# Turned context blocks on ScalarE's DMA queue, block 1 turned on TensorE, seven even blocks loaded turned

### Which function is being tuned?

```python
x = x + xattn(layernorm(x), ctx_768, mask)      # the change acts here
x = x + attn(layernorm(x))                      # self-attention over the batch axis
x = x + ffn(layernorm(x))                       # ternary weights
# xattn, context (8, 2048, 384), 8 heads of 64:
q = (x @ W_q).reshape(b, n, 8, 64)
k = (context @ W_k).reshape(b, j, 8, 64)
v = (context @ W_v).reshape(b, j, 8, 64)
sim = einsum('bihd,bjhd->bhij', q, k) * scale   # masked with -max where mask is 0
out = einsum('bhij,bjhd->bihd', softmax(sim), v).reshape(b, n, 512) @ W_o + b_o
```

### What does the change do?

The turned loads after the first three move from SyncE's queue to ScalarE's, where the load that follows block s-1 in its buffer is issued in step s, after the copy of probabilities. Blocks 8 and 14 join the loaded ones. Block 1 leaves them: TensorE turns it between the two halves of the scores of block 0, into banks that are free then, with a low part at an address of its own; its context is loaded once and early. `LOADED` becomes 3, 5, 7, 8, 9, 11 to 17, 19, 21, 22, 23, 25, 26, 27, 29, 30, 31.

```diff
--- before.py
+++ after.py
@@ -95,6 +95,7 @@
 
         ctxT_hi = at("ctxT_hi", 0, 2, CK, QK, dt=F32R)
         ctxT_lo = at("ctxT_lo", 12, CK, QK, dt=F32R)
+        ctxT_first_lo = at("ctxT_first_lo", 84, CK, QK, dt=F32R)
         ctxT_raw = [at(f"ctxT_raw{i}", kib, CK, QK) for i, kib in enumerate((18, 24, 78))]
         ctxT_whole_lo = [at(f"ctxT_whole_lo{i}", kib, CK, QK, dt=F32R) for i, kib in enumerate((18, 24, 78))]
         ctx_raw = at("ctx_raw", 30, SLOTS, KT, CD)
@@ -198,8 +199,15 @@
         def quarter(s):
             return s // NQ, s % NQ
 
-        LOADED = sorted(list(range(1, STEPS, 2)) + [12, 16, 22, 26, 30])
+        LOADED = sorted(list(range(3, STEPS, 2)) + [8, 12, 14, 16, 22, 26, 30])
         TURNED_HERE = [n for n in range(STEPS) if n not in LOADED]
+        LATER_HERE = [n for n in TURNED_HERE if n != 1]
+
+        def turned_into(s, k):
+            return (pT_bank, u_bank, side_bank)[k] if s == 1 else ctxT_bank[k]
+
+        def turned_low_part(s):
+            return ctxT_first_lo if s == 1 else ctxT_lo
         TR = 3
 
         def high_part(n):
@@ -258,8 +266,6 @@
             def load_turned(n):
                 b, q = quarter(n)
                 i = LOADED.index(n)
-                if i >= TR:
-                    sp.wait_ge(score_ps, LOADED[i - TR] + 1)
                 sp.dma_start(ctxT_raw[i % TR][:], ctx_t[b, q].rearrange("p (k j) -> p k j", k=CK)).then_inc(ctxT_in[i % TR], 16)
 
             def load_mask(b):
@@ -284,21 +290,19 @@
                 sp.dma_start(wk_s[:, 2 * half:2 * half + 2], wk_t[half].rearrange("p (k n) -> p k n", k=2)).then_inc(wk_in[half], 16)
             load_ctx(0)
             sp.dma_start(mask_s[:, 0, 0:QK], mask[0, :, 0:QK]).then_inc(mask_first, 16)
-            load_turned(1)
+            load_ctx(1)
             load_ctx(2)
             sp.dma_start(mask_s[:, 0, QK:S], mask[0, :, QK:S]).then_inc(mask_in[0], 16)
-            load_turned(3)
+            load_turned(LOADED[0])
             sp.dma_start(onehot_f[0:QL, :], onehot_in).then_inc(const_in, 16)
             sp.dma_start(apart_f[0:QL, :], apart_in).then_inc(const_in, 16)
             sp.dma_start(bo_s[:], bo).then_inc(bo_in, 16)
             load_ctx(4)
+            load_turned(LOADED[1])
+            load_ctx(6)
             load_turned(LOADED[2])
-            load_ctx(6)
-            load_ctx(1)
             load_mask(1)
             for s in range(STEPS + 1):
-                if s in LOADED[:-TR]:
-                    load_turned(LOADED[LOADED.index(s) + TR])
                 for n in CONTEXT_ORDER[5:]:
                     if s == COMES_IN[n]:
                         load_ctx(n)
@@ -377,10 +381,13 @@
             def turn_context(s, k):
                 n = CK * TURNED_HERE.index(s) + k
                 pe.wait_ge(ctx_in[slot(s)], landed(s))
-                if n >= CK:
-                    pe.wait_ge(ctxT_lo_done, n - CK + 1)
+                if s == 1:
+                    pe.wait_ge(qk_lo_done, H)
+                elif s:
+                    before = LATER_HERE[LATER_HERE.index(s) - 1]
+                    pe.wait_ge(ctxT_lo_done, CK * TURNED_HERE.index(before) + k + 1)
                 for t in range(KT):
-                    last = tr(ctxT_bank[k][:, t * P:(t + 1) * P], ctx_raw[:, slot(s), t, k * P:(k + 1) * P], ident[:])
+                    last = tr(turned_into(s, k)[:, t * P:(t + 1) * P], ctx_raw[:, slot(s), t, k * P:(k + 1) * P], ident[:])
                 last.then_inc(ctxT_ps, 1)
 
 
@@ -423,6 +430,8 @@
                         mm(to, qk_hi[:, k, b, :], ctxT_hi[:, 0, k, :], start=(k == 0), stop=False)
                         mm(to, qk_lo[:, k, b, :], ctxT_hi[:, 0, k, :], start=False, stop=False)
                     for k in range(CK):
+                        turn_context(1, k)
+                    for k in range(CK):
                         pe.wait_ge(ctxT_lo_done, k + 1)
                         last = mm(to, qk_hi[:, k, b, :], ctxT_lo[:, k, :], start=False, stop=(k == CK - 1))
                     last.then_inc(score_ps, 1)
@@ -433,7 +442,7 @@
                         low = ctxT_whole_lo[LOADED.index(s) % TR][:, k, :]
                     else:
                         pe.wait_ge(ctxT_lo_done, CK * TURNED_HERE.index(s) + k + 1)
-                        low = ctxT_lo[:, k, :]
+                        low = turned_low_part(s)[:, k, :]
                     mm(to, qk_hi[:, k, b, :], ctxT_hi[:, s % 2, k, :], start=(k == 0), stop=False)
                     mm(to, qk_hi[:, k, b, :], low, start=False, stop=False)
                     last = mm(to, qk_lo[:, k, b, :], ctxT_hi[:, s % 2, k, :], start=False, stop=(k == CK - 1))
@@ -493,7 +502,7 @@
                 mm(mean_bank[w][:, 448:448 + PIECES], ones[:], abs_part[:, w, :], start=True, stop=True).then_inc(mean_ps, 1)
 
             for s in range(STEPS + LAG_V):
-                if s + 1 in TURNED_HERE:
+                if s + 1 in TURNED_HERE[2:]:
                     for k in range(CK):
                         turn_context(s + 1, k)
                 if s < STEPS:
@@ -698,7 +707,7 @@
                 act.wait_ge(ctxT_ps, n + 1)
                 if s >= 2:
                     act.wait_ge(score_ps, s - 1)
-                cp(ctxT_hi[:, 0, k, :], ctxT_bank[k][:]).then_inc(ctxT_hi_done, 1)
+                cp(ctxT_hi[:, s % 2, k, :], turned_into(s, k)[:]).then_inc(ctxT_hi_done, 1)
 
             for half in range(2):
                 act.wait_ge(xnT_ps, half + 1)
@@ -761,14 +770,21 @@
                 act.wait_ge(uT_ps, b + 1)
                 cp(uT[:, :, b, :], side_bank[:, 0:CD].rearrange("p (k r) -> p k r", k=CK)).then_inc(uT_done, 1)
 
+            def load_turned(n):
+                b, q = quarter(n)
+                i = LOADED.index(n)
+                act.wait_ge(score_ps, LOADED[i - TR] + 1)
+                nc.scalar.dma_start(ctxT_raw[i % TR][:], ctx_t[b, q].rearrange("p (k j) -> p k j", k=CK)).then_inc(ctxT_in[i % TR], 16)
+
             for k in range(CK):
                 turned_high(0, k)
-            whole_high(1)
             for s in range(STEPS + LAG_V):
                 if STEPS <= s < STEPS + LAG_T:
                     exponentials(s - LAG_T)
                 if 0 <= s - LAG_V < STEPS:
                     turned_probs(s - LAG_V)
+                if s - 1 in LOADED[:-TR]:
+                    load_turned(LOADED[LOADED.index(s - 1) + TR])
                 if s + 1 in TURNED_HERE:
                     for k in range(CK):
                         turned_high(s + 1, k)
@@ -900,7 +916,7 @@
             def turned_low(s, k):
                 n = CK * TURNED_HERE.index(s) + k
                 dve.wait_ge(ctxT_hi_done, n + 1)
-                tt(ctxT_lo[:, k, :], ctxT_bank[k][:], f32(ctxT_hi[:, 0, k, :]), ALU.subtract).then_inc(ctxT_lo_done, 1)
+                tt(turned_low_part(s)[:, k, :], turned_into(s, k)[:], f32(ctxT_hi[:, s % 2, k, :]), ALU.subtract).then_inc(ctxT_lo_done, 1)
 
             for h in range(H):
                 dve.wait_ge(qk_hi_done, h + 1)
```

### What does the profiler show before the change?

One profiled execution on the slowest core, in us unless ns is written; L12 is line 12 of the kernel. 1 busy time (PEld: TensorE's weight loads), 2 busy tenths in 40 slices (PEclk: granted clock), 3 DMA queues, 4 the chain that ended last, 5 costly groups with the idle time before them and its releaser, 6 DMA issues.

```text
span 272.4 us, 4209 instructions; the slowest of 8 cores (266.6 to 272.4 us)
## 1 busy us (share of the span) xinstructions
PE 264.4 (97%) x1510; PEld 215.2 (79%) x1510; DVE 195.7 (72%) x303; ACT 191.1 (70%) x317; POOL 28.1 (10%) x41
## 2 busy tenths in 40 slices
PE   8899999999999999999999999999999999999985
PEld 7877777797887887978879787677688988789474
DVE  2088779775875889999867457978215867888793
ACT  1375665889879889889697678898665777561422
POOL 1003034014030014006000200000000000001000
PEclk9999999999999999998898899999999988999999
DMA  5999999999999998999899979999999940000001
GB/s 134 300 338 340 324 347 340 331 325 311 340 330 339 324 336 269 284 306 335 228 344 322 337 268 271 321 338 327 333 344 331 312 145 0 0 2 0 2 0 39
DMA packets 17604, 69.58 MB, mean 255 GB/s; under 512 B 1680, under 2 KB 2336, under 8 KB 17584
## 3 DMA queue, kind: packets, MB, share of 16 engines
q1 hardware_dynamic: 17584, 69.32, 78.0%
HBM read 69.05 MB, written 0.26 MB: 254 GB/s over the span
## 4 chain that ended last, share of the span: by engine, by line
PE 83%; DMA 6%; DVE 4%; SPq 3%; ACT 1%; issue 1%; POOL 0%; DVEq 0%; ACTq 0%
PE bank L474 19%; PE bank L437 7%; PE bank L439 7%; PE bank L438 7%; PE bank L551 6%; DMA ctx_raw<-ctx 6%; PE bank L451 5%; PE bank L383 5%; PE bank L469 3%; PE bank L471 3%; PE bank L470 3%; PE bank L645 2%; PE bank L565 2%; PE bank L537 1%; PE bank L675 1%
## 5 line engine op out<-in xcount | busy, mean ns | idle before, releaser
L474 PE MATMUL bank<-ctx_raw,pT 128*128 128x384 f32 x152 | 53.5, 495 | 0.0
L915 DVE TENSOR_TENSOR ctxT_whole_lo<-ctxT_raw,ctxT_hi 128x1536 fp32r<-128x1536 f32 x21 | 37.6, 1792 | 6.4 <-ACT ctxT_hi L722 6.3
L474 PEld LDWEIGHTS bank<-ctx_raw,pT 128*128 128x128 f32 x152 | 28.8, 193 | 16.9 <-issue 2.1
L722 ACT CAST ctxT_hi<-ctxT_raw 128x1536 fp32r<-128x1536 f32 x21 | 31.1, 1480 | 15.6 <-PE bank L439 13.2
L437 PE MATMUL bank<-ctxT_hi,qk_hi 128*128 128x512 f32 x93 | 39.7, 427 | 0.0
L348 POOL TENSOR_SCALAR bias<-mask_s 128x512 bf16<-128x512 uint8 x32 | 25.8, 830 | 120.3 <-DMA mask_s<-mask 119.5
L439 PE MATMUL bank<-ctxT_hi,qk_lo 128*128 128x512 f32 x93 | 37.2, 400 | 0.0
L968 DVE SCALAR_TENSOR_TENSOR tern<-mlp_raw,half_mean,tern 128x1024 fp8e4<-128x1024 f32 x24 | 30.7, 1321 | 0.9 <-ACT tern L758 0.9
L758 ACT ACTIVATE tern<-mlp_raw,half_mean 128x1024 fp8e4<-128x1024 f32 x24 | 26.3, 1142 | 0.5 <-DVE half_mean L960 0.5
L939 DVE CUSTOM_DVE_ANT_0 probs<-bank,bias,negm 128x512 f32<-128x512 f32 x24 | 17.9, 747 | 11.4 <-PE bank L439 11.3
L752 ACT ACTIVATE tern<-mlp_raw 128x1024 fp8e4<-128x1024 f32 x24 | 25.2, 1053 | 0.9 <-DMA mlp_raw<-gate_t 0.9
(11 more groups left out here) (150 smaller groups left out, 459.6 us busy)
## 6 DMA issues: line engine op xcount, KB each, us to landing
ctx_raw<-ctx SPq DMA_DIRECT2D x32, 768.0 KB, 11.9
ctxT_raw<-ctx_t SPq DMA_DIRECT2D x21, 768.0 KB, 8.9
mlp_raw<-gate_t SPq DMA_DIRECT2D x8, 512.0 KB, 14.3
mlp_raw<-up_t SPq DMA_DIRECT2D x8, 512.0 KB, 12.0
mlp_raw<-down_t SPq DMA_DIRECT2D x8, 512.0 KB, 10.8
wq_s<-wq SPq DMA_DIRECT2D x1, 2048.0 KB, 18.0
wk_s<-wkv SPq DMA_DIRECT2D x1, 2048.0 KB, 24.3
wv_s<-wkv SPq DMA_DIRECT2D x1, 2048.0 KB, 19.6
```

Source lines behind the costliest of these rows:

```text
L474: last = mm(to, pT[:, s % 2, t * P:(t + 1) * P], ctx_raw[:, slot(s), t, :], start=(q == 0 and t == 0), stop=(q == NQ - 1 and t == KT - 1))
L722: cp(ctxT_hi[:, s % 2], ctxT_raw[i % TR][:]).then_inc(whole_hi_done, 1)
L915: tt(ctxT_whole_lo[i % TR][:], ctxT_raw[i % TR][:], f32(ctxT_hi[:, s % 2]), ALU.subtract).then_inc(whole_lo_done, 1)
```

### How fast was the old version?

| | |
|---|---|
| time, median of 3 runs (range) | 272.86 us (272.71 to 273.55) |
| profiled execution: time / span of its slowest core | 274.22 us / 272.4 us |
| TensorE matmul busy | 264.4 us (97%) |
| VectorE busy | 195.7 us (72%) |
| ScalarE busy | 191.1 us (70%) |
| DMA moved | 69.58 MB, mean 255 GB/s |
| chain that ended last | TensorE 83%, DMA 6%, VectorE 4%, SyncE's queue 3% |

### What was predicted before the run?

TensorE was taken to bound the middle, pulled to ScalarE's pace in four steps. Sum: 272.9 - 1.5 (one turning less) + 14 (added waits) = about 285 us, range 276 to 294.

### What happened to the run time?

The edit cost 7.8% of the run time.

| | before | after |
|---|---|---|
| time, median of 5 runs (range) | 273.25 us (272.71 to 273.84) | 294.64 us (294.13 to 296.16) |
| profiled execution, span of its slowest core | 272.4 us | 292.3 us |
| TensorE matmul busy | 264.4 us (97%) | 267.9 us (92%) |
| DMA moved | 69.58 MB | 70.37 MB |

The kernel became slower: ratio 1.0779, 95% interval 1.0739 to 1.0819, or 21.4 us.

A forecast was written before the change was run, and what follows sets the result against it.

The forecast's parts named there:

- TensorE sets the pace of the middle, and ScalarE, waiting in order, would pull it to its own: Middle: TensorE's chain has no gap, 5.09 us a step; ScalarE's in-order waits stretch four steps to 9.1 to 12.0 us.
- The four steps that wait for blocks 14 to 17 lose 13 to 18 us: Blocks 14 to 17: 4.0 to 6.9 us lost per step, 16 to 28 us, brought to 13 to 18 by slack and faster landings.
- Loads that go out only three blocks ahead are to blame: Blocks 14 to 17: buffers free only three blocks before, at least four earlier; ScalarE waits on loads taking 6.0 to 8.9 us.
- Elsewhere perhaps 1 us more of waits: Outside those four steps: loads go out later than SyncE sent them, for perhaps 1 us more of waits.
- TensorE's clock: The prediction's sum, 272.9 - 1.5 + 14, has no term for TensorE's clock.
- One turning fewer saves 1 to 2 us: TensorE: block 1 turned, blocks 8 and 14 loaded, so one turning less, alone worth 1 to 2 us.
- The price of a turning: TensorE in the middle: turning a block costs it 1.31 us more than a block that comes turned.

### Why was the prediction right in its direction and too small?

The forecast was 285 us, 276 to 294. **The main cause: the turned loads were moved to ScalarE, which also waits for them.** The kernel took 294.64 us against 273.25. With these loads alone put back on SyncE, and blocks 1, 8 and 14 left as changed, it stood at 0.9975 of the kernel before (interval 0.9932 to 1.0018), and ScalarE waited at most 9.7 us for turned data on a core in place of 31.2 on the traced one (30.5 to 34.2 on all eight). On the whole the extra cost is not a slower transfer: the medians from issue to landing are 8.9 us before, 9.1 after. It is the moment. The buffer for block 14 was free when the scores of block 11 were done. After the change that was at 72.5 us, the load went out at 76.80 and landed at 87.17, 14.7 us from free buffer to data. With SyncE sending it the same way took 7.2 us, 67.98 to 75.22, so of the 7.5 us between them 4.3 are the late issue and some 3 a longer landing of this one load. For block 16 the buffer was free at 83.8 us and the load went out at 96.13: ScalarE stood waiting for block 14 meanwhile, and what that held up came after. Over blocks 14 to 17 together, on the slowest core of either kernel, 31.7 us passed between free buffer and issue, where SyncE needed 0.8; from issue to landing the four took 28.9 us, with SyncE 33.0.

Point by point:

- *TensorE sets the pace of the middle, and ScalarE, waiting in order, would pull it to its own: right.* The chain after runs load, ScalarE, VectorE, TensorE, and TensorE has idle time of 6.90 us ahead of one attention.
- *The four steps that wait for blocks 14 to 17 lose 13 to 18 us: right in size.* These are the four that are loaded only three blocks ahead. The steps took 36.5 us in place of 22.6, 13.9 more, or 15.2 with the turning of block 14 that they save (1.31 us) added back. The forecast's sum put 14 for this and the 1 us elsewhere together, the lowest that its own terms allow; with the middle of 13 to 18 it would have come to 287.9 us. TensorE was idle for 11.3 us of that stretch (36.6 less 25.31 busy, where it had none before) and busy 2.7 us longer. But the waits were not alike, as the forecast had them: 7.19, 0.78, 5.49 and 2.42 us. The load sent at 87.28, with SyncE's queue nearly empty, landed in 4.4 us, and the next, sent at 96.13, took 8.1 again.
- *Loads that go out only three blocks ahead are to blame: half right.* They cost most when ScalarE sends them: with blocks 8 and 14 turned on TensorE again, so that no load goes out less than four blocks ahead, the cores with a mean clock of 0.98 or more took 8.2 us longer than before (276.8 against 268.6), and 18.1 with the change as it is. Sent by SyncE, the same lead of three costs nothing that the ratio of the whole shows, though those four steps still took 27.0 us in place of 22.6 on the slowest core. The lead and the place of issue hurt together.
- *Elsewhere perhaps 1 us more of waits: this is the step that failed.* By step 12 the kernel was already 6.1 us late (77.35 against 71.23; 4.6 in the median of the eight cores), 1.2 of it at the first copy of probabilities (33.90 against 32.71), ahead of any wait for a load that ScalarE sent. Block 9, four blocks ahead, made ScalarE wait 4.48 us: sent at 40.30, landed at 51.15. About half of the gap to the forecast of 285 us is here. From step 16 to the end the spans are equal, 178.4 and 178.5 us, but the traced core of before ran at a clock of 0.86 for 40 us of that and the one after did not. The four cores of before that kept their clock there took 172.7 to 175.3 us, so 3 to 6 us more were lost behind step 16, where ScalarE waited 3.21, 0.78, 2.55 and 1.24 us; how much of that is waits and how much clock was not told apart.
- *TensorE's clock was left out of the sum, at nothing.* After an idle stretch the granted clock was 0.50 from 91.2 to 95.8 us, the lower of its two levels, and the attention there took 4.18 us in place of 2.09. Three attentions in all went like this, at 54.22 (4.54 us, 2.58 at full clock), 91.16 and 108.26, about 6 us, part of the 13.9 us in the four steps and of the 6.1 by step 12. The Trainium skill, TensorE: Matmul & The Clock Gate, section "HAM oscillation — how this bites in real kernels", tells of matmul bursts that start at the low clock after waits for DMA; the trace agrees, 0.32 us a product after the gap and 0.17 later.
- *One turning fewer saves 1 to 2 us: not shown apart.* With SyncE sending, that saving and ScalarE's remaining waits together come out as no difference. The price of a turning was right: where block 8 is no longer turned, from the copy of step 7 to that of step 8, that kernel took 4.62 us (44.85 to 49.47) in place of 5.93 (44.20 to 50.13), 1.31 less. What turning block 1 costs at the start is not shown.

### What carries over to other kernels?

Let an engine that has nothing else to do in order send the loads that a busy engine waits for. If the consumer itself sends them, its place in the program, and not the free buffer, sets when they go out, and each wait makes its next load late: 96.13 us here for a buffer that was free at 83.8. Before moving a load, measure from free buffer to data, 7.2 and 14.7 us here for one block, rather than from issue to landing, whose median hardly moved. A gap of a few microseconds in a TensorE-bound stretch costs more than itself when the clock falls behind it: 6.9 us idle here, then 4.18 us for an attention of 2.09.

### What was not expected of the hardware?

A load on ScalarE's queue did not get a share of the DMA engines at once. Packets, MB and share of the queues after, for 78 to 80 us and then for 80 to 82 us (q1 is SyncE's, q10 ScalarE's; the load went out at 76.80):

```profile
q1 hardware_dynamic: 131, 0.71, 100.9%
...
q1 hardware_dynamic: 81, 0.46, 72.2%
q10 hardware_dynamic: 37, 0.23, 29.1%
```

For over 3 us none of its packets was moved, while contexts that SyncE had sent earlier went on. The load at 40.30 had none before 43 us. With SyncE's queue nearly empty, a load sent at 87.28 had its first packets between 88 and 88.5 us and landed 4.4 us after it was sent. The Trainium skill, DMA: Bandwidth & Descriptors, section "Queues, rings and completion order", says that each DMA engine takes turns between the queues that have work for it. In the window from 80 us the rows agree. From 76.8 to 80 the issued load got no turn: if its packets were ready at the engines by then, the rule did not hold here and the measurement decides. Whether they were, no row shows, and what held them back was not tried.
